# A DLRM tower on one core: gathers 9 to 47 follow the landing of the gather in front instead of VectorE's counts

### Which function is being tuned?

```
e = stack([tbl_f[ids[:, f]] for f in range(32)], axis=1)        # 512 x 32 x 16
x0 = xk = e
for W in (W0, W1, W2):                                          # each gives 64 rows
    xk = relu(einsum('bmd,bhd,mhk->bkd', x0, xk, W))
    outs.append(sum(xk, axis=2))
h = concatenate([concatenate(outs, 1), dense_ctx], 1)           # 512 x 208
h = maximum(h @ W_top1 + b_top1, 0)
h = maximum(h @ W_top2 + b_top2, 0)
y = h @ W_top3
```

### What does the change do?

The entries of PACED for gathers below 48 are taken out, and so are those of BEHIND_SPREAD for gathers 11 to 45. AFTER_ROW, which held gather 8 alone, holds every third gather from 8 to 47: 13 more. What the gathers move, their order and the order of the products stay.

```diff
-PACED = {12: 1, 13: 2, 14: 4, 17: 5, 18: 6, 19: 7, 20: 8, 22: 9, 24: 11, 25: 14, 26: 15, 28: 16, 29: 17, 30: 18,
-    31: 19, 33: 20, 36: 24, 37: 25, 38: 26, 39: 27, 40: 28, 43: 30, 44: 31, 45: 32, 46: 33, 47: 34, 48: 36, 49:
...
+PACED = {48: 36, 49: 37, 51: 38, 53: 40, 54: 41, 56: 43, 57: 44, 59: 45, 60: 46, 61: 47, 62: 48, 63: 49, 64: 51, 67:
...
-BEHIND_SPREAD = {10: 1, 11: 3, 15: 4, 24: 5, 26: 6, 36: 7, 43: 8, 45: 9, 55: 10, 61: 11, 80: 12, 85: 13, 93: 14}
-
-AFTER_ROW = (8,)
+BEHIND_SPREAD = {10: 1, 55: 10, 61: 11, 80: 12, 85: 13, 93: 14}
+
+AFTER_ROW = (8, 11, 14, 17, 20, 23, 26, 29, 32, 35, 38, 41, 44, 47)
```

### Where does the old version spend its time?

The page is one execution under the profiler, slowest core; times in us unless marked ns, Lnnn a source line. Parts: engine busy times, 40 slices in busy tenths (PEclk is TensorE's granted clock), DMA queues, the critical chain, the costliest instruction groups (busy, mean ns, idle before and its releaser), DMA issues.

```text
span 334.3 us, 4669 instructions
## 1 busy us (share of the span) xinstructions
PE 304.4 (91%) x1798; PEld 123.6 (37%) x1798; DVE 281.4 (84%) x172; ACT 49.3 (15%) x70; POOL 246.1 (74%) x195
## 2 busy tenths in 40 slices
PE   0298899989988989899999999999999999999997
PEld 0264445544433443233333333333333333333334
DVE  0039799899999999999999999999998979999110
ACT  1010002020111210110222201130130012020011
POOL 5657776777777897899979798979979487649200
PEclk9999999999999999999999999999999999999999
DMA  5264775748758998696999895825899895230000
GB/s 175 82 189 102 236 200 149 231 114 262 243 166 277 351 270 265 228 324 198 296 313 312 311 325 176 318 43 172 287 379 350 289 239 126 46 99 0 2 0 0
DMA packets 34161, 68.09 MB, mean 204 GB/s; under 512 B 5723, under 2 KB 14939, under 8 KB 34139
## 3 DMA queue, kind: packets, MB, share of 16 engines
q1 hardware_dynamic: 23418, 56.77, 50.7%
q10 hardware_dynamic: 6624, 9.96, 10.5%
q0 software_dynamic: 4096, 1.06, 3.2%
HBM read 55.51 MB, written 2.03 MB: 172 GB/s over the span
## 4 chain that ended last, share of the span: by engine, by line
PE 54%; DMA 13%; POOL 7%; DVE 4%; issue 2%; SPq 1%; ACT 0%; ACTq 0%; DVEq 0%; POOLq 0%
PE acc L1025 46%; DMA rotated<-fields 5%; POOL gathered L705 4%; DVE vz L791 4%; DMA fields_sb<-fields 3%; POOL pz L732 2%; DMA hidden<-relu_out 2%; DMA fields<-gathered 2%; PE factor L1037 2%; PE acc L1021 1%; PE factor L1032 1%; PE factor L955 1%; PE factor L1044 1%; DMA gathered<-in_table,index 1%; PE acc L1037 1%
## 5 line engine op out<-in xcount | busy, mean ns | idle before, releaser
L791 DVE TENSOR_TENSOR vz<-fields_sb,factor 128x1024 f32<-128x1024 f32 (+3 forms) x113 | 230.2, 2090 | 9.9 <-PE factor L955 6.5
L1025 PE MATMUL acc<-vz,w_sb 128*64 128x512 f32 (+1 forms) x1232 | 226.6, 503 | 11.4 <-DVE vz L791 9.6
L705 POOL DMA_INDIRECT gathered<-in_table,index x128 | 121.7, 951 | 40.0 <-issue 27.9
L1025 PEld LDWEIGHTS acc<-vz,w_sb 128*64 128x64 f32 x1232 | 84.7, 138 | 137.1 <-issue 90.8
L732 POOL TENSOR_TENSOR pz<-fields_sb,hidden 128x1024 f32<-128x1024 f32 (+1 forms) x52 | 117.9, 2293 | 20.7 <-DMA hidden<-relu_out 9.6
L1025 PE MATMUL acc<-pz,w_sb 128*64 128x512 f32 (+1 forms) x208 | 50.5, 579 | 0.0
L907 ACT ACTIVATE relu_out<-acc 128x512 f32<-128x512 f32 (+1 forms) x30 | 15.4, 513 | 147.8 <-PE acc L1025 114.9
L876 ACT ACTIVATE factor<-hidden 128x1024 f32<-128x1024 f32 (+1 forms) x23 | 20.2, 879 | 68.0 <-DMA hidden<-relu_out 37.4
L791 DVE TENSOR_TENSOR vz<-rotated,factor 128x2048 f32<-128x2048 f32 x12 | 27.0, 2282 | 0.7 <-DMA rotated<-fields 0.7
L1025 PEld LDWEIGHTS acc<-pz,w_sb 128*64 128x64 f32 x208 | 14.4, 137 | 29.6 <-issue 24.4
L841 DVE TENSOR_REDUCE feats<-relu_out 128x32 f32<-128x512 f32 (+1 forms) x30 | 17.1, 572 | 7.0 <-ACT relu_out L907 6.9
(11 more groups left out here) (37 smaller groups left out, 59.5 us busy)
## 6 DMA issues: line engine op xcount, KB each, us to landing
fields_sb<-fields SPq DMA_DIRECT2D x48, 512.0 KB, 5.4
rotated<-fields SPq DMA_DIRECT2D x24, 512.0 KB, 6.3
fields_sb<-fields SPq DMA_DIRECT2D x32, 256.0 KB, 3.7
hidden<-relu_out ACTq DMA_DIRECT2D x30, 256.0 KB, 5.7
own<-fields SPq DMA_DIRECT2D x6, 512.0 KB
gathered<-in_table,index POOLq DMA_INDIRECT x128, 3.6
hidden<-relu_out ACTq DMA_DIRECT2D x16, 128.0 KB, 4.2
fields<-gathered SPq DMA_DIRECT2D x6, 256.0 KB, 3.3
```

The source lines that it names most:

```text
L705: nc.gpsimd.indirect_dma_start(gathered[:, pair % GRING, j, :], None, table, bass.IndirectOffsetOnAxis(ap=index[:, i:i + 1], axis=0)).then ...
L791: nc.vector.tensor_tensor(vz[:, at:at + nt, 0:cols].rearrange("p t (a n) -> p t a n", n=half), src[:, t:t + nt, col:col + cols].rearrange( ...
L1025: last = nc.tensor.matmul(acc_of(step, ab), w_sb[layer][:, kt, :], z[:, ab * half:(ab + 1) * half], start=start and j == 0, stop=stop and ...
```

### How fast was the old version?

| | |
|---|---|
| time, median of 3 runs | 335.77 us (335.3 to 336.0) |
| profiled execution: its own time, its span | 336.13 us, 334.3 us |
| TensorE busy | 304.4 us (91%) |
| VectorE busy | 281.4 us (84%) |
| GpSimd busy | 246.1 us (74%) |
| ScalarE busy | 49.3 us (15%) |
| gathers (GpSimd, line 705) | 128, 121.7 us busy, 40.0 us idle before them |
| of that idle time, "issue" | 27.9 us |
| issue to landing of a gather, median | 3.6 us |
| granted TensorE clock | 1.00 in every stretch |

### What happened to the run time?

Change in run time: +6.0%.

| | before | after |
|---|---|---|
| time, median | 335.3 us (10 runs beside the changed kernel) | 355.34 us (354.4 to 356.62, 9 runs) |
| ratio | | 1.0605 (95% interval 1.0587 to 1.0624) |
| profiled execution: own time, span | 336.13, 334.3 us | 355.11, 353.3 us |
| idle time of GpSimd before gathers, by landings | 1.6 us, once | 28.8 us, 14 times |
| start of gather 47 | 70.59 us | 90.04 us |

The change makes the kernel 20 us slower.

What follows compares the result with a forecast made beforehand. GpSimd was taken to set the order: thirteen waits of 1.5 us, 19.5 us, less about 2.2 and 3.3 us coming back, leave about 14 us; 335.8 + 14 = 350 us, with 342 to 360 us in 8 cases of 10.

Steps and rivals of the forecast that it cites:

- thirteen round trips: GpSimd's in-order program: thirteen new landing waits, 19.5 us together, hold every later gather and product.
- the counts held little back: GpSimd's gathers: removed pacing returns about 2.2 us, mostly gather 11's wait of 1.55 us.
- The rival named in the prediction: Stores have slack and gathers start earlier in the first 25 us: near 334 us; faster by over 0.2% given 4%.
- a wait costs a round trip: GpSimd before a gather: waiting for the previous gather's landing is not empty; gather 8 already shows 1.34 us.
- The size of one wait: GpSimd at each of thirteen new waits: 1.5 us taken, 19.5 us together.
- strongest way to worse: GpSimd's landings take 3.6 us under load, 2.4 us per wait, ending near 360 us; no separate chance given.
- What comes back: GpSimd: about 2.2 us of removed pacing and about 3.3 us already in the way of a product.
- nothing gives the time back: Behind the gathers: VectorE and TensorE each over 90% busy afterwards, so the delay of about 14 us stays.
- the rows of gathers 48 to 63 have no slack: Block stored at 94.51 us: VectorE reads its rotated tiles at 108.27 after waiting 0.55 us, so delay reaches the end.
- the second one first: TensorE, before that block's rows matter, meets the late opposite products, beginning with the second; no size given.

### Why was the prediction right, and which term of it was too small?

**The main cause.** The prediction said that GpSimd's program, in which every later gather and product stands, would be held by thirteen round trips, and that this reaches the end. That is what happened. The change makes the kernel 20 us slower, 335.3 to 355.34 us, because thirteen gathers wait for the landing of the gather just sent, 27.0 us of waiting in GpSimd's in-order program. That program was already sending gathers back to back and had no room, so gather 47 started 19.45 us later, gather 63 as well, and the span grew by 19.0 us. With the waits alone, and all counts kept, the kernel took 356.36 us; with the counts alone taken out it took 335.22 us, as before.

**That the counts held little back** was right, and even more so at the end than in the sum: gather 11's wait of 1.55 us was real, and without the counts gather 47 started 3.5 us earlier, but gather 48, whose count stayed, waited 2.10 us, and nothing measurable was left. The rival named in the prediction, an end near 334 us, rested on earlier gathers without the counts; they are earlier only where the waits are left out.

**That a wait costs a round trip** was right. With as many waits put on rows that had landed long before, the kernel took 335.04 us, and a met wait did not lengthen the 0.30 us between two gathers.

**The size of one wait is the term that was too small.** The prediction took 1.5 us each, 19.5 us for thirteen, from two places of the trace before: 2.59 us from gather 7 to gather 8 and 2.45 us from gather 47 to the store of its rows, 1.34 and 1.2 us above the pitch of 1.25 us. In the changed kernel the eleven waits with no product in front of them idle 2.19 us on average; with 0.94 us of its own work that is a pitch of 3.13 us where 1.25 us is usual, so 1.88 us each, 24.4 us for thirteen. The page's median from issue to landing, 3.6 us, which the prediction kept for its strongest way to worse, would have done no better: by it a wait costs 2.35 us, and the same sum ends near 361 us. It is no figure of this stretch either. The trace before holds the landings of its first eight gathers alone, sent by 12.5 us (2.3 to 5.8 us); in the stretch from 16 to 75 us it has none. In the changed kernel the landings of the gathers sent from 45 to 90 us have a median of 2.7 us (2.3 to 3.6), with about 0.25 us more until the gather behind them starts. The Trainium skill, in DMA: Bandwidth & Descriptors, section "Anatomy of one DMA — SWDGE (gpsimd) path", puts the fixed cost of a transfer sent by GpSimd at about 2.0 us whatever its size, most of it the receipt of the write. The shortest landing of the changed kernel, 2.2 us, agrees with that; the median of 2.7 us is over it, in a kernel that moves 193 GB/s in all.

**What comes back** was put at 5.5 us. The idle times of the two traces give: 27.0 us of new waits less the 3.9 us of issue (13 times 0.30) that stood there anyway makes 23.1; the removed counts between gathers 11 and 26 gave back about 2.4 us, and the 1.70 us in which GpSimd waited for the second opposite product's transfer is gone, so 19.0. Gather 47 is 19.45 us late; 0.23 us of this is already there at gather 8, so the idle times account for all but 0.2 us. The work beside gathers 23 and 35 took about 1.4 us off their waits (2.10 and 0.84 us instead of twice 2.19), inside the 27.0. So this term was well judged, and the miss of 5 us, 350 against 355.34, is the size of one wait: 24.4 us less 5.5 us would have made 354.7 us.

**That nothing gives the time back** was right, though one of its reasons was not. Over seven kernels the start of gather 63 ran from 89.36 to 110.84 us, and the time from it to the end of the span was always 243.3 to 244.4 us. With six of the thirteen waits it started at 100.00 us and the kernel took 344.97 us, in the middle. The reason given, that VectorE and TensorE are each over 90% busy afterwards, holds for VectorE only to about 300 us: it was busy for 98% of 120 to 290 us of the kernel before and for 12.74 of the last 34 us. TensorE was busy for 31.82 of these 34 us.

**That the rows of gathers 48 to 63 have no slack** was read from VectorE's wait of 0.55 us for their rotated tiles, and it was nearly right. In the kernel before, their store did not wait for gather 63: it went out 3.95 us after that gather's start, behind the loads of the block in front. In the changed kernel it waited for the landing and went out 3.49 us after the start. So about 0.5 us was absorbed there: the store is 19.0 us late where gather 63 is 19.45 us late. VectorE's read of the tiles is only 17.56 us late; the delay is 19.43 us again at a product of VectorE that stands right behind a late product of GpSimd. Both the rows and GpSimd's own products carry the delay, and no run takes them apart.

**That TensorE meets the late products "the second one first"** was wrong in a detail: it waited 1.66 us for the first of them already, then 5.43 and 2.40 us. Nor did the prediction name block 4's field tiles, for which VectorE waited 6.0 us in four pieces. Neither adds to the sum: up to gather 63 the delay is accounted for by GpSimd's own idle times, and behind it the time is constant.

**What stays open.** TensorE's granted clock fell to a mean of 0.83 in two stretches of 20 us of the changed kernel, each of which has over 5 us without matmuls. The constant 243.3 us says that this did not add to the loss behind gather 63. Ahead of it no idle time of GpSimd from gather 9 on that TensorE ended was longer than 0.48 us, so the stalls did not delay the gathers either. A run meant to take the stalls away without moving the gathers took 355.78 us, but one of the stalls, 5.4 us, only moved to another product, so a kernel without stalls and with late gathers was not seen.

### What carries over to other kernels?

A wait for the transfer just sent costs an in-order issuing engine the whole round trip less one pitch, each time, and it adds up when the engine has no idle time in front of the next deadline. Pick an instruction behind the change (here gather 63, the last of the next block to be loaded) and follow its start through the kernels: where end minus that start stays constant, as here to 1.1 us, the difference in time is made ahead of it. For the price of a landing ask which landings a median covers. Here it covered the first eight gathers of 128 and gave 2.35 us a wait, the two single rows gave 1.2 and 1.34 us, and the measured 1.88 us lay between them, so both belong in the range. A wait on something that has landed earlier cost nothing that the trace or the time shows.

### What did the runs show of the hardware?

- A gather of 128 rows of 64 bytes landed 2.2 to 6.0 us after its issue in the changed kernel. The trace tells this of 48 of the 128: the median is 2.7 us for those sent from 45 to 90 us and 4.6 us for those sent from 160 to 200 us. GpSimd's idle time at a single wait for one was 1.6 to 4.6 us over these kernels where no other work lay in front of it.
- A wait that was already met added nothing that the trace shows: 0.30 us between two gathers with and without it.
- TensorE's granted clock was 1.00 (2.4 GHz) in every stretch of the kernel before. In the changed kernel TensorE stood still for 5.43 us, up to 63.32 us, in front of the second opposite product. The granted clock was 1.00 from 50 to 60 us, 0.50 (1.2 GHz) from 62 to 66 us and 1.00 again from 68 us. The eight matmuls of that product took 1.12 us together, 0.61 us before. That this did not show at the end was not expected.
